# A decoder layer on one core: who scales the experts' inputs, a wait on GpSimd, and new places in the step order

**Profiler page.** The page is one execution under the profiler, slowest core; times in us unless marked ns, Lnnn a source line. Parts: engine busy times, 40 slices in busy tenths (PEclk is TensorE's granted clock), DMA queues, the critical chain, the costliest instruction groups (busy, mean ns, idle before and its releaser), DMA issues.

```text
span 871.7 us, 16152 instructions
## 1 busy us (share of the span) xinstructions
PE 717.9 (82%) x4814; PEld 506.3 (58%) x4814; DVE 689.0 (79%) x3930; ACT 467.2 (54%) x925; POOL 312.7 (36%) x305
## 2 busy tenths in 40 slices
PE   3597752888899788978899888979899789789897
PEld 2142431445676466745676556746676467678797
DVE  5649699799878998699878998689978996987200
ACT  3072922286357743486356844487357746645443
POOL 6002214032433362341433264341533244534443
PEclk9577985589999998989999999999999999999999
DMA  5600637100010035000010126000010001000000
GB/s 169 160 3 11 249 123 165 36 9 1 4 34 8 25 109 116 1 14 2 2 37 2 32 90 135 2 14 1 5 34 9 2 1 37 1 7 1 8 4 4
DMA packets 24609, 36.31 MB, mean 42 GB/s; under 512 B 2703, under 2 KB 22083, under 8 KB 22339
## 3 DMA queue, kind: packets, MB, share of 16 engines
q1 hardware_dynamic: 23803, 28.98, 13.1%
q10 hardware_dynamic: 720, 6.30, 1.8%
HBM read 25.45 MB, written 9.62 MB: 40 GB/s over the span
## 4 chain that ended last, share of the span: by engine, by line
DVE 40%; PE 39%; issue 7%; ACT 5%; POOL 4%; DMA 3%; SPq 0%; POOLq 0%; ACTq 0%; DVEq 0%
DVE Sc L1259 16%; PE bank L852 16%; DVE top_next L1264 8%; PE bank L867 6%; PE bank L704 4%; DVE nmax L1202 4%; DVE top_first_sb L1244 3%; PE bank L720 2%; PE bank L734 2%; PE bank L788 2%; POOL hh L1131 2%; DVE Ec L1271 2%; DVE yT L1173 1%; PE bank L862 1%; PE bank L780 1%
## 5 line engine op out<-in xcount | busy, mean ns | idle before, releaser
L1131 POOL TENSOR_TENSOR hh<-xe_mem 128x512 f32<-128x512 f32 x128 | 163.5, 1279 | 288.6 <-ACT xe_mem L882 274.3
L1202 DVE TENSOR_REDUCE nmax<-bank 128x1 f32<-128x512 f32 x256 | 164.0, 683 | 58.7 <-PE bank L704 58.0
L1259 DVE MATCH_REPLACE8 Sc<-top_next,Sc 128x77 f32<-128x77 f32 x768 | 161.0, 223 | 0.0
L882 ACT ACTIVATE xe_mem<-bank 128x512 f32<-128x512 f32 x128 | 76.3, 596 | 126.7 <-PE bank L852 126.7
L852 PE MATMUL bank<-x2T,w_sb 128*128 128x256 f32 (+1 forms) x576 | 135.4, 362 | 2.3 <-DVE On L1223 1.4
L867 PE MATMUL bank<-hh,w_sb 128*128 128x256 f32 x448 | 119.7, 390 | 8.2 <-POOL hh L1131 8.1
L852 PE MATMUL bank<-xeT,w_sb 128*128 128x256 f32 x448 | 119.5, 390 | 3.1 <-DVE hres L1317 3.1
L1264 DVE MAX8 top_next<-Sc 128x8 f32<-128x77 f32 x768 | 116.2, 224 | 0.0
L704 PE MATMUL bank<-KS,QS 96*128 96x512 bf16 x256 | 103.2, 446 | 15.0 <-DMA QS<-parts_q 10.2
L1016 ACT ACTIVATE xe_mem<-bank 128x512 f32<-128x512 f32 x128 | 76.4, 597 | 67.7 <-PE bank L852 65.7
L934 ACT ACTIVATE pool_mem<-bank 128x512 f32<-128x512 f32 x192 | 103.2, 616 | 17.4 <-PE bank L720 17.1
(11 more groups left out here) (150 smaller groups left out, 1002.8 us busy)
## 6 DMA issues: line engine op xcount, KB each, us to landing
w_sb<-in_w ACTq DMA_DIRECT2D x3, 2048.0 KB, 13.1
parts_k<-kq_p SPq DMA_DIRECT2D x12, 384.0 KB, 2.6
KS<-parts_k SPq DMA_DIRECT2D x24, 192.0 KB
QS<-parts_q SPq DMA_DIRECT2D x24, 192.0 KB
pool_mem<-parts_qc SPq DMA_DIRECT2D x21, 192.0 KB
parts_q<-kq_p SPq DMA_DIRECT2D x12, 128.0 KB, 1.8
parts_qc<-qc_p SPq DMA_DIRECT2D x24, 64.0 KB, 1.5
pool_mem<-in_x SPq DMA_DIRECT2D x4, 256.0 KB, 3.0
```

What stands on the lines that cost most here:

```text
L882: return nc.scalar.activation(out, in_, ACT.Identity, **more)
L1131: tt(hh[:, i % 2, :], sg[:, i % 2, :], h3s[:, i % 2, :], ALU.mult).then_inc(s["hidden_done"], 1)
L1202: v.tensor_reduce(nmax[:, g, j, t:t + 1], ring[place % RING][:, :], AX.X, ALU.max, negate=True).then_inc(s["maxed"], 1)
L1259: v.match_replace(tile, top, tile, TAKEN).then_inc(s["select_step"], 1)
```

**Timings so far.**

| | before |
|---|---|
| median of 3 runs | 871.41 us |
| profiled execution | 873.48 us, span 871.7 us |
| TensorE matmuls busy | 717.9 us (82%) |
| VectorE busy | 689.0 us (79%) |
| ScalarE busy | 467.2 us (54%) |
| GpSimd busy | 312.7 us (36%) |
| mean granted TensorE clock | 0.922 |
| chain that ended last | VectorE 40%, TensorE 39%, issue 7%, ScalarE 5%, GpSimd 4%, DMA 3% |

**Reference program.**

```python
x = layernorm(x + self_attn(x))      # 16 heads of 8; its own norm with gamma and beta inside
x = layernorm(x + cross_attn(x, ctx))  # each query keeps its 32 largest of 77 scores, softmax over them
x = layernorm(x + ffn(x))

def ffn(x):                          # 8 experts, 512 wide; comb is zero but for the best two of a token
    out = 0
    for e in range(8):
        h = silu(x @ w1[e]) * (x @ w3[e])
        out = out + comb[:, e:e+1] * (h @ w2[e])
    return out
```

**Modification.** ScalarE no longer scales token tile 1 in units 0 to 6; GpSimd does it with a second instruction of the same form, ahead of tile 0, and signals once for both. TensorE waits for that one signal. At `ffn_norm` GpSimd now waits until VectorE has normalised the output. The tables of places are replaced by others (for `gate_turn`, the last number of each JOIN entry: 40, 40, 40, 39, 40, 39 become 41, 36, 41, 39, 36, 40, and in START_JOIN 28 becomes 27); the steps themselves are the same.

```diff
--- before.py
+++ after.py
@@ the tables of places, in part @@
-JOIN = (((3, 5, 13, 13, 15, 21, 28, 31, 40), (16, 17, 18, 19, 24, 27, 29, 31, 40)), ((3, 5, 10, 12, 15, 21, 28, 31, 40), (16, 17, 18, 19, 24, 26, 28, 31, 39)), ((3, 5, 10, 12, 15, 21, 28, 31, 40), (16, 17, 18, 19, 24, 27, 29, 31, 39)))
-FIRST = (((21, 39, 40, 42, 48), (26, 41, 41, 45, 47)), ((21, 39, 39, 43, 48), (26, 41, 41, 45, 45)), ((21, 39, 39, 41, 49), (26, 40, 41, 45, 45)))
-SELECT_LATE = ((57, 57, 58, 58, 58), (54, 55, 55, 57, 61, 62))
+JOIN = (((3, 8, 13, 15, 15, 24, 28, 31, 41), (16, 17, 18, 19, 24, 26, 27, 29, 36)), ((3, 5, 12, 12, 15, 21, 28, 31, 41), (16, 17, 18, 19, 24, 26, 28, 31, 39)), ((3, 6, 9, 11, 15, 21, 27, 28, 36), (16, 17, 18, 19, 24, 27, 29, 31, 40)))
+FIRST = (((23, 39, 39, 42, 48), (26, 41, 41, 45, 47)), ((24, 41, 42, 44, 51), (27, 41, 41, 42, 42)), ((23, 40, 40, 42, 50), (26, 40, 40, 44, 44)))
+SELECT_LATE = ((57, 61, 61, 63, 63), (52, 56, 58, 58, 59, 60))
...
-END_EXPERTS = (0, 52, 102, 129)
+END_EXPERTS = (0, 52, 102, 134)
...
@@ -823,11 +823,9 @@
                         last.then_inc(s["logits_done"], 1)
                     elif name == "gate_turn":
                         te.wait_ge(s["xe_done"], x.nth(i))
-                        if not in_halves(x):
-                            te.wait_ge(s["xe1_done"], x.nth())
                         for n in range(turned_banks(x)):
                             if in_halves(x) and n == 1:
-                                te.wait_ge(s["xe1_done"], x.nth(i))
+                                te.wait_ge(s["xe1_done"], i + 1)
                             dst = bank_in_turn(place, name, x, i, n)
                             for k in range(4):
                                 e, t = (4 * n + k, i) if in_halves(x) else (2 * n + k // T, k % T)
@@ -990,12 +988,9 @@
                         act.wait_ge(s["diff_done"], x.nth(i))
                         those = tiles(x, i)
                         nc.scalar.activation(gd[:, 1, those[0]:those[-1] + 1], gd[:, 0, those[0]:those[-1] + 1], ACT.Tanh, scale=0.5).then_inc(s["gate_curved"], 1)
-                    elif name == "gate_scale":
+                    elif name == "gate_scale" and in_halves(x):
                         act.wait_ge(s["comb_done"], x.nth(i))
-                        if not in_halves(x):
-
-                            ge(act, "hidden_done", x.unit(NF))
-                        t, some = (i, range(E // 2, E)) if in_halves(x) else (1, range(E))
+                        t, some = i, range(E // 2, E)
                         for e in some:
                             last = nc.scalar.activation(scaled(x)[0][:, t, e, :], x2[:, x.par, t, :], ACT.Identity, scale=comb[:, t, e:e + 1])
                         last.then_inc(s["xe1_done"], 1)
@@ -1120,6 +1115,9 @@
 
                             ge(pool, "hidden_done", x.unit(NF))
                         many = E // 2 if in_halves(x) else E
+                        if not in_halves(x):
+                            tt(scaled(x)[0][:, 1, :, :], x2[:, x.par, 1, :].unsqueeze(1).to_broadcast([P, E, P]),
+                               comb[:, 1, :].unsqueeze(2).to_broadcast([P, E, P]), ALU.mult)
                         tt(scaled(x)[0][:, i, 0:many, :], x2[:, x.par, i, :].unsqueeze(1).to_broadcast([P, many, P]),
                            comb[:, i, 0:many].unsqueeze(2).to_broadcast([P, many, P]), ALU.mult).then_inc(s["xe_done"], 1)
                     elif name == "expert_w3":
@@ -1131,6 +1129,9 @@
                         tt(hh[:, i % 2, :], sg[:, i % 2, :], h3s[:, i % 2, :], ALU.mult).then_inc(s["hidden_done"], 1)
                     elif name == "ffn_out":
                         inverse_root("var4_done", "rstd4_done", x, i, tiles(x, i))
+                    elif name == "ffn_norm":
+
+                        pool.wait_ge(s["out_done"], x.nth(i))
                 done()
             run(pool, walk)
 
```

More of the change, by code:

```diff
@@ L175 @@
 VALUE_LAG = 4
-EXPERT_FRONT = (((0, 0, 0, 0, 1, 2, 3, 4, 5, 6, 7, 7, 8, 9, 10, 12, 12, 13, 14, 16, 16, 17, 17, 18, 20, 21, 22, 23, 24, 25, 26, 27, 28, 30, 31, 31), (5, 6, 7, 8, 9, 10, 11, 12, 13, 14, 15, 16, 16, 18, 20, 23, 23, 23, 23, 23, 27, 28, 29, 31, 31)), ((0, 0, 0, 0, 1, 2, 3, 4, 5, 6, 7, 7, 8, 9, 10, 12, 12, 13, 14, 16, 16, 17, 17, 18, 20, 21, 22, 23, 24, 25, 26, 27, 28, 30, 31, 31), (5, 6, 7, 8, 8, 10, 11, 12, 13, 14, 15, 16, 16, 18, 20, 23, 23, 23, 23, 23, 27, 28, 29, 31, 31)), ((0, 0, 0, 0, 0, 1, 2, 3, 4, 5, 6, 7, 7, 8, 9, 10, 12, 12, 13, 14, 16, 16, 17, 17, 18, 20, 21, 22, 23, 24, 25, 26, 27, 28, 30, 31, 31), (5, 6, 7, 8, 9, 10, 11, 12, 13, 14, 15, 16, 16, 18, 20, 23, 23, 23, 23, 23, 27, 28, 29, 31, 31)))
@@ L178 @@
-TAIL_FRONT = (((0, 1, 3, 5, 13), (10,)), ((0, 1, 3, 5, 13), (12,)), ((0, 1, 3, 5, 13), (7,)))
-SELECT_FRONT = (((0, 6, 7, 13), ()), ((0, 6, 8, 13), ()), ((0, 6, 7, 13), ()))
+EXPERT_FRONT = (((0, 0, 0, 0, 1, 2, 3, 4, 5, 6, 7, 7, 8, 9, 10, 12, 12, 13, 14, 15, 16, 17, 17, 18, 20, 21, 22, 23, 24, 25, 26, 27, 28, 30, 31, 33), (5, 6, 7, 8, 9, 10, 11, 12, 13, 14, 15, 16, 16, 18, 19, 23, 23, 23, 23, 23, 27, 28, 29, 31, 31)), ((0, 0, 0, 0, 1, 2, 3, 4, 5, 6, 7, 7, 8, 9, 10, 12, 12, 13, 14, 16, 16, 17, 17, 18, 20, 21, 22, 23, 24, 25, 26, 27, 28, 30, 31, 31), (5, 6, 7, 8, 8, 10, 11, 12, 13, 14, 15, 16, 16, 18, 20, 23, 23, 23, 23, 23, 27, 28, 29, 31, 31)), ((0, 0, 0, 0, 0, 1, 2, 3, 4, 5, 6, 7, 7, 8, 9, 10, 12, 12, 13, 14, 16, 16, 17, 17, 18, 20, 21, 22, 23, 24, 25, 26, 27, 28, 30, 31, 31), (5, 6, 7, 8, 9, 10, 11, 12, 13, 14, 15, 16, 16, 18, 20, 23, 23, 23, 23, 23, 27, 28, 29, 31, 32)))
@@ L180 @@
+TAIL_FRONT = (((0, 0, 2, 3, 12), (11,)), ((0, 1, 4, 6, 14), (11,)), ((0, 1, 3, 5, 13), (5,)))
+SELECT_FRONT = (((0, 6, 7, 13), ()), ((0, 6, 8, 12), ()), ((0, 6, 7, 13), ()))
 VALUE_FRONT = (((7, 15), (0,)), ((8, 15), (0,)), ((7, 15), (1,)))
-JOIN = (((3, 5, 13, 13, 15, 21, 28, 31, 40), (16, 17, 18, 19, 24, 27, 29, 31, 40)), ((3, 5, 10, 12, 15, 21, 28, 31, 40), (16, 17, 18, 19, 24, 26, 28, 31, 39)), ((3, 5, 10, 12, 15, 21, 28, 31, 40), (16, 17, 18, 19, 24, 27, 29, 31, 39)))
-FIRST = (((21, 39, 40, 42, 48), (26, 41, 41, 45, 47)), ((21, 39, 39, 43, 48), (26, 41, 41, 45, 45)), ((21, 39, 39, 41, 49), (26, 40, 41, 45, 45)))
@@ L190 @@
-START_JOIN = (5, 8, 9, 11, 16, 16, 19, 25, 28)
+JOIN = (((3, 8, 13, 15, 15, 24, 28, 31, 41), (16, 17, 18, 19, 24, 26, 27, 29, 36)), ((3, 5, 12, 12, 15, 21, 28, 31, 41), (16, 17, 18, 19, 24, 26, 28, 31, 39)), ((3, 6, 9, 11, 15, 21, 27, 28, 36), (16, 17, 18, 19, 24, 27, 29, 31, 40)))
+FIRST = (((23, 39, 39, 42, 48), (26, 41, 41, 45, 47)), ((24, 41, 42, 44, 51), (27, 41, 41, 42, 42)), ((23, 40, 40, 42, 50), (26, 40, 40, 44, 44)))
+SELECT_LATE = ((57, 61, 61, 63, 63), (52, 56, 58, 58, 59, 60))
+TAIL_MIDDLE = (((1, 2, 5, 6), (0, 4, 5, 9, 12, 12, 14, 17)), ((1, 3, 5, 8), (0, 4, 5, 9, 12, 13, 16, 19)), ((1, 2, 4, 6), (2, 4, 5, 8, 13, 13, 16, 19)))
@@ L191 @@
+PREP = ((4, 6), (4, 6), (4, 6))
+SELECT_MIDDLE = (((0, 2, 3, 5, 11, 13, 13), (0, 3, 4, 6, 9, 11, 15, 15, 15, 15)), ((0, 0, 0, 2, 9, 13, 13), (1, 3, 4, 6, 9, 11, 16, 18, 18, 18)), ((0, 2, 3, 5, 10, 14, 15), (1, 2, 4, 6, 10, 10, 15, 17, 17, 17)))
+VALUE_MIDDLE = (((1, 12), (2, 15, 25)), ((1, 12), (3, 11, 23)), ((1, 11), (3, 11, 23)))
+START_JOIN = (4, 7, 8, 10, 18, 18, 18, 24, 27)
 WEIGHTS_LAG = 1
@@ L248 @@
 RAMP = (0, 52)
-RAMP_TAIL = (62, 65, 66, 68, 72, 74, 77, 78, 91)
-RAMP_FIRST = (98, 100, 100, 100, 101)
-RAMP_SELECT = (101, 105, 109, 109, 111, 114)
+RAMP_TAIL = (62, 65, 66, 67, 71, 73, 77, 77, 89)
+RAMP_FIRST = (97, 100, 100, 104, 104)
+RAMP_SELECT = (101, 107, 108, 108, 113, 115)
 def self_places(x, start):
@@ L295, in body @@
             + schedule_self(b, 1, this1, tail=this0, first=this0, select=last1, join=last1, ffn=last2))
[L299 to L305, removed]
-END_EXPERTS = (0, 52, 102, 129)
+END_TAIL = (0, 2, 6, 9, 12, 15, 15, 20, 28)
+END_SELECT = ((0, 3, 7, 10, 12, 16, 16, 21, 24, 24), (33, 36, 41, 41, 44, 46, 48, 52, 62, 67, 67, 71, 73, 82, 86, 86))
+END_VALUE = ((12, 13, 19, 26), (46, 58, 75, 94))
+END_FIRST = (21, 32, 32, 32, 34)
+END_JOIN = ((27, 32, 33, 36, 40, 42, 42, 47, 49), (60, 65, 67, 69, 73, 75, 80, 84, 88), (96, 98, 100, 105, 105, 107, 110, 113, 116))
+END_EXPERTS = (0, 52, 102, 134)
 def epilogue():
```

**Forecast.** From self-attention to experts, VectorE and ScalarE were taken as nearly full, with VectorE and TensorE each holding about 40% of the chain of waits. Sum: 871.4 - 2 - 6 + 1 = 864.4; predicted 864 us, range 854 to 874.

**Effect.** Run time stayed within half a per cent, up by 0.43%.

The changed kernel takes 877.35 us (median of 20 runs, 874.99 to 879.01), the kernel before 872.49 us on the same chips (20 runs, 867.02 to 877.61). The ratio of the runs is 1.0043, with a 95% interval of 1.0026 to 1.0060: slower by about 0.4%. (The ratios in this document are those on record with the runs; they differ by up to 0.2% from the quotient of the two medians, here 1.0056.) The profiled execution has a span of 875.8 us at a mean granted TensorE clock of 0.921; before it was 871.7 us at 0.922.

What follows compares the result with a forecast made beforehand.

Steps and rivals of the forecast that it cites:

- the strongest way to end slower: TensorE, in order, stands 2.5 us at the transposes in each of seven units: about 880 us; over 1% slower given 0.12.
- The wait ends a contention of GpSimd and VectorE and wins some 6 us: Output's normalising: sixteen instructions cost 6.5 us in place of 13.7, 7.2 us less, mostly on the chain; 6 counted.
- ScalarE's relief: Eight scaling activations leave ScalarE in each of seven units, about 2.4 us a unit; only 2 us counted as gain.
- the later transposes: Transposes of the scaled inputs can start some 2.5 us later, 17 us over seven units; 1 us counted as cost.
- VectorE's selection does not need the transposes: At the later transposes: one reason given for letting only 1 us of their 17 us delay stay on the chain.
- most of them one place later: New places put most transposes of the scaled inputs one place later; a reason for counting only 1 us of delay.
- The moved places count as zero, give or take 6 us: The other moved places, apart from those of the transposes, were counted as zero, give or take 6 us.
- GpSimd's longer work meets no one else: No such term; for GpSimd's second multiply, 13.3 us in all, the prediction said only that GpSimd has room.

**Why the prediction was wrong.**

The forecast was 864 us, about 1% faster, and named 880 us as the strongest way to end slower. The change made the kernel slower by 0.43% (877.35 us).

**The main cause: two parts of the change together cost more than its third part wins.** GpSimd's wait for the normalised output alone wins 0.85% (865.70 us). Moving the second tile's scaling from ScalarE to GpSimd takes most of that back: with both, and the old places, the kernel is at 0.9981 of before (872.72 us). The new places of the steps take the rest and more: with all of the change the kernel is at 1.0043, and with the new places alone, on the old engines, at 1.0045 (877.70 us). Against the forecast, the scaling was the larger miss (5.8 us lost where 1 us was to be won) and the places the other (5.4 us where none was counted). Of 874 us the change splits as follows, each term the difference of two ratios; by their intervals the first part holds to about 2 us, the other two to 2.5:

| part | ratio goes from, to | us |
|---|---|---|
| GpSimd waits until the output is normalised | 1.0000 to 0.9915 | -7.4 |
| GpSimd, not ScalarE, scales the second tile | 0.9915 to 0.9981 | +5.8 |
| new places | 0.9981 to 1.0043 | +5.4 |
| all | 1.0000 to 1.0043 | +3.8 |

**Point by point:**

- *The wait ends a contention of GpSimd and VectorE and wins some 6 us.* Right. Alone it won 7.4 us (ratio 0.9915), and the sixteen normalising instructions fell from 13.7 us to 4.9 us. The forecast had them at 6.5 us, by the mean of the other normalising, which holds collisions itself. The Trainium skill, "SBUF — State Buffer", section "Who interferes with whom", says that VectorE in a two-port mode and GpSimd share a pair of ports that one of them holds for its whole instruction while the other fully blocks, and that tensor_scalar and casts can enter such modes. The traces agree: behind two multiplies of 1.90 us the pair of normalising instructions took 3.76 us, behind one 2.17 us, free of them 0.60 us, and GpSimd's multiply kept its 1.90 us throughout.
- *ScalarE's relief is worth about 2 us, the later transposes cost about 1 us.* Wrong: these two terms were mis-sized. Moving the scaling cost 5.8 us instead of winning 1. ScalarE's tile was not what TensorE waited for: before, in five of the seven units, ScalarE had scaled it before GpSimd began the other (from 274.36 to 276.80 us, GpSimd from 278.43 us). ScalarE's load fell by 13.7 us (467.2 to 453.5); what that is worth by itself was not run apart from the second multiply. The cost lies where work is handed on. With both multiplies on GpSimd behind the wait, and the old places, TensorE stood for the scaled inputs 17.5 us in all seven units (0.2 to 3.8 us in each), against 3.9 us with the wait and one multiply and 1.2 us before. The forecast reasoned that VectorE's selection does not need the transposes; but TensorE takes its steps in the order of the list, and the scores matrices behind the transposes wait with them. A second wait was not in the forecast at all: GpSimd's next task, a subtraction whose result ScalarE puts through an exponential, begins behind the second scaling, and ScalarE stood for it 7.8 us against 2.2 us. Where they meet, transposes and subtraction both begin as the second multiply ends, so the traces don't say how much of the 5.8 us each costs. Also, "most of them one place later" misreads the new places: of the transposes of the seven units three come one place later, one stays, and three come earlier, two of these by four places.
- *The strongest way to end slower is TensorE standing 2.5 us in each unit: about 880 us.* The standing came, 17.5 us in all with the old places, and the time did not: that kernel took 872.72 us. Against the one that has the wait alone TensorE stood 13.6 us more, and 5.8 us of that reached the end. That the changed kernel's 877.35 us lies near 880 is chance: it stands only 11.4 us, and the places brought it there.
- *The moved places count as zero, give or take 6 us.* Their size was inside that margin, but they cost: 5.4 us. The new places of tail, preparation and selection alone cost 0.56% (877.57 us, from 0.9981 to 1.0037 of before); those of join, experts and first maxima did not cost (869.47 us, 0.9957). The first set loses 4.5 us in one stretch of 25 us, around 226 to 256 us of its profile. TensorE is busy 3.4 us longer there with nearly the same matmuls, 133 against 132, at a granted clock of 0.83 against 0.93; over all executions the clock's share of the loss is smaller, 2.2 of 4.8 us. The changed kernel loses 3.4 us in the same stretch.
- *GpSimd's longer work meets no one else.* This was silent in the forecast. In two units of the changed kernel the scaling now lies ahead of the splitting of the maxima, and two copies there took 1.43 us each in place of 0.17 (all such copies rose from 2.8 to 6.0 us). The kernel that has these join places and nothing else of the new ones shows the same collision (5.3 us) and is none the slower, so it is not the cause.

**What stays open.** The two sets of places together would give +0.56% - 0.24%, or a ratio of 1.0013, and the changed kernel has 1.0043. With these intervals (about 0.4% on the sum) that gap may be noise. If it is real, it lies in the places of the start and of the end, which were not run alone, or in how the parts meet. In the profiles the changed kernel loses a further 1.6 us between 714 us and the end, where the kernel with the engines' part and the old places loses 0.2 us; but the kernel with all the new places and the old engines loses nothing there, so the places of the end alone don't explain it. Why TensorE's clock fell earlier and for longer with the new tail and selection places isn't settled either. With them TensorE stood 2.0 us and the clock fell during that; with the old places it stood 2.65 us and the clock fell 1.4 us after TensorE had gone on.

**What to carry to other kernels.**

A wait can pay: when GpSimd's long instruction and VectorE's short one become ready at the same signal, holding GpSimd back for the 0.6 us that VectorE needs won 0.85% here. Before moving work from a full engine to an idle one, look at who waits for the result, and at what the idle engine does next. ScalarE had mostly finished its 2.4 us of scaling before GpSimd began its 1.9 us; on GpSimd alone it was 3.8 us in a row, and TensorE and ScalarE, which take their work in the listed order, stood for the difference. And when a change brings both an edit and a new schedule, run them apart: here the edit's best part won 7.4 us, its other part lost 5.8, the schedule lost 5.4, and the first measurement showed only their sum.

**What the runs showed of the hardware.**

The mean granted clock of TensorE differs between these schedules, which all run the same 4814 matmuls, and as much between executions of one of them: 0.916 to 0.933 over 23 executions of the kernel before. By the medians over executions, the two fastest kernels have the highest clocks (0.925 with the wait alone, 0.926 with the join's places), the kernel before has 0.922, the changed kernel 0.919, and the slowest kernel, with both multiplies and no wait, has the lowest (0.914; 0.915 with the tail and selection places). The kernel with the engines' part and the old places falls out of the order: it is no slower than before at 0.917. So this is a relation, not a shown cause.

VectorE's reductions of the maxima (683 ns before, 682 after) and its search of the eight largest (1.22 us for eight, beside GpSimd's multiply at 385.21 us) were not slowed by GpSimd, as far as their times show. The normalising and the small copies were.
